# Pairs 5 and 6 in score banks of their own, and pair 5's exps ahead of OH, in an eight-phase attention kernel

## The chip, the cores and the metric

The kernel runs on one Trainium2 chip, on all 8 cores. Each core handles two of the sixteen sequences and loads all the weights itself; the cores exchange nothing. The time is that of the slowest core, in microseconds (us) on the device.

## The reference

`x` is 16 x 128 x 256, the context 16 x 128 x 192, all in float32. Four blocks follow one another:

```
h = layernorm(x);  x = attention(h, h)   + x      # L0: self, 16 heads of 64
h = layernorm(x);  x = attention(h, ctx) + x      #     cross
h = layernorm(x);  x = (u * gelu(gate)) @ Wo + x  #     u, gate = split(h @ Wp)
x = layernorm(attention8x256(x, ctx, mask) + x)   # L1: 8 heads of 256
x = attention(layernorm(x), ctx) + x              # L2: cross
self, cross, feed-forward as in L0                # L3
attention: softmax(q k^T * scale) v @ Wo + bo
```

## The kernel before

The eight blocks are phases 0 to 7 of `KIND`: self, cross, ff, l1, cross, self, cross, ff. The change concerns the five phases of kind self and cross (0, 1, 4, 5, 6). In them the 16 heads go as eight pairs, s = 0 to 7 in the code (the title counts from 1, so "pairs 5 and 6" are s = 4 and 5; from here on the pairs go by s). A pair's tile of scores is 128 x 512: two heads times two sequences.

Every float32 product is made of three passes of a rounded high part and a low part (`three`, L1078 to L1080). ScalarE rounds (weights at L586 into WH, outputs at L618 and L626 into OH), and GpSimd (L518) or VectorE (L945) subtracts to get the low parts WL; VectorE makes OL (L890, L900).

The work of a pair runs: `pair` (projections into psG), `drain_pair` (VectorE, QK), `scores` (TensorE, L1212), `maxima` (VectorE, L849, or L856 for two pairs at once), `exps` (ScalarE, L611, four instructions, each with an accumulator read), `reciprocals` (VectorE, L865), `normalise` (GpSimd, L525; the last pair on VectorE, L872), `turn` (TensorE transposes, L1229), `drain_turned` (VectorE, PT, L877), `weigh` (TensorE, L1244, with V), OH and OL, `output` (TensorE, with Wo, summed over pairs), `last_outputs` for pairs 6 and 7. In phase 0 the context is turned as well (L1182), rounded by ScalarE (`round_context`, L605, L606) and split by VectorE (L832, L833).

The order of each engine is written out by hand in one function per engine; each engine takes its instructions strictly in that order and waits on semaphores. GpSimd has in a cross phase, from the middle on: `normalise(3)`, (4), (5), two weight subtractions, `normalise(6)`.

PSUM has eight banks of 128 x 512: psG (2), psS[0] and psS[1] (2 each), psTM (2: psT and psM). The score tile of a pair lies in the halves of two banks. Before the change pairs 4 and 5 share psTM and pairs 6 and 7 share psS[0]:

```
score_tiles = [psS[0], psS[1], psTM, psS[0], psTM, psTM, psS[0], psS[0]]
score_at = [0, 0, 0, 0, 0, GT, 0, GT]
```

At the start, x and the halves of the first Q and K weights are loaded ahead of the rest; ScalarE rounds the halves (L736, L742), GpSimd subtracts the first halves (L541), VectorE the second (L1060).

Of the kernel before, what the change touches and what calls it, by code (L numbers as in the profile page):

```python
# [19 lines left out]
ALU = mybir.AluOpType  # L20
# [280 lines left out]
def build(nc, t, out):  # L301
    with ExitStack() as ctx:
# [41 lines left out]
        psM = psTM[:, 1, :].rearrange("p (b n) -> p b n", b=B)  # L344

# [8 lines left out]
        half_hi, half_lo = sem("half_hi"), sem("half_lo")  # L354
# [34 lines left out]
        def split_done(i):  # L389
            whole = [(lo_done[e], low_count(e, i)) for e in LO_COLS if has_low(e, i)]  # L390
            return whole + [(half_lo, i + 1)] if i < HALVED else whole
# [8 lines left out]
        score_tiles = [psS[0], psS[1], psTM, psS[0], psTM, psTM, psS[0], psS[0]]  # L400
        score_at = [0, 0, 0, 0, 0, GT, 0, GT]
# [15 lines left out]
        def turned_bank(ph, s):  # L417

            if KIND[ph] == L1:
                return psT[:, :]  # L420
            return psS[0 if s in (6, 7) else 1][:, s % 2, :]

        def weighed_two(n):

            return psT if n else psS[0][:, 0, :]
# [8 lines left out]
        last_banks = [psT[:, 0:D], psS[0][:, 1, 0:D]]  # L434
# [72 lines left out]
        def _(pool):  # L507
# [31 lines left out]
            for i in range(HALVED):  # L539
                pool.wait_ge(half_hi, i + 1)  # L540
                pool.tensor_tensor(half(WL[:, i, :], i, 0), half(raw[:, i, :], i, 0), half(WH[:, i, :], i, 0).bitcast(F32),  # L541
                                   ALU.subtract).then_inc(half_lo, 1)
# [34 lines left out]
        def _(act):  # L577
# [84 lines left out]
            def attention(ph):  # L662
# [3 lines left out]
                for d in range(DOUBLES):  # L666
                    if 2 <= d <= 4:
# [4 lines left out]
                    if ph == 0 and d == 2:  # L672
                        round_context()
                    if d < 4:
                        exps(ph, 2 * d)
                        if ph == 0 and d == 0:
# [60 lines left out]
            act.wait_ge(ident_ready, 2)  # L737
            act.wait_ge(norms_loaded, 16)
            split_x(0)
# [10 lines left out]
        def _(dve):  # L750
# [151 lines left out]
            def layer_end(ph):  # L902
# [16 lines left out]
                else:  # L919
# [3 lines left out]
                    dve.tensor_tensor(XB[:, :, :], psM[:, :, :], XB[:, :, :], ALU.add).then_inc(sum_ready, 1)  # L923
                    dve.wait_ge(sum_ready, sums)

                def merge(b):

                    if KIND[ph] != L1:
                        dve.wait_ge(out_done, outs_before(ph, 7 + b))
                        dve.tensor_tensor(X[:, b, :], last_banks[b], XB[:, b, :], ALU.add).then_inc(merged, 1)  # L930
# [16 lines left out]

            def attention(ph):
                drain_pair(ph, 0)
                drain_pair(ph, 1)  # L950
# [19 lines left out]
                maxima_of_two(ph, 4)  # L970
                reciprocals(ph, 3)
                if ph == 0:
# [85 lines left out]
            for i in range(HALVED):  # L1058
                dve.wait_ge(*rounded(i))
# [411 lines left out]
```

## Time and profile before

| | us |
|---|---|
| median of 3 runs | 311.45 |
| lowest and highest run | 309.83, 311.66 |
| the profiled execution, its time | 307.89 |
| its slowest core (core 2), first to last instruction | 306.0 |
| the other cores' spans | 300.2 to 305.3 |

The page is of core 2. An engine's busy time is the union of its instructions; PE is TensorE's matmuls, DVE is VectorE, ACT is ScalarE, POOL is GpSimd, SP issues the transfers. A matmul's row lasts longer than the time from its start to the next one's start, because matmuls overlap; the distance between starts is what TensorE needs for it.

### The profile page before, as it was taken

How to read it: one execution, taken by the hardware profiler on the slowest of the kernel's cores; microseconds unless marked ns; L12 is line 12 of the kernel's file. 1: busy time of each engine (PE TensorE's matmuls, PEld its weight loads, DVE VectorE, ACT ScalarE, POOL GpSimd, SP SyncE). 2: the span in 40 equal slices, each digit the busy share in tenths (PEclk: the TensorE clock that was granted, in tenths of full speed). 3: DMA queues.
4: the chain of work that ended last, by engine and by line, in shares of the span. 5: the costliest groups of instructions: out<-in, count | busy, mean ns of one | idle time of the engine just before them, and what ended most of it. 6: DMA issues, size and time to landing. Idle time of an engine off the chain costs nothing.

```text
span 306.0 us, 6507 instructions; the slowest of 8 cores (300.2 to 306.0 us)
## 1 busy us (share of the span) xinstructions
PE 297.0 (97%) x2464; PEld 271.5 (89%) x2464; DVE 184.8 (60%) x466; ACT 197.4 (64%) x559; POOL 205.1 (67%) x119
## 2 busy tenths in 40 slices
PE   7899999999999999999999999999999999999996
PEld 7788889888899998899999978899888978889895
DVE  4666553868636444156542977776556587868534
ACT  1587885488865974864653468956686647892331
POOL 0375699557992996697878037898598955699000
PEclk9998999999998988989989999999999999999999
DMA  5999439982278488558454201057724560000001
GB/s 113 218 259 266 129 87 205 168 184 69 86 209 178 71 211 227 158 151 199 126 178 136 77 0 71 22 189 184 227 78 126 137 184 31 1 2 0 2 0 36
DMA packets 28319, 38.21 MB, mean 125 GB/s; under 512 B 2560, under 2 KB 17920, under 8 KB 28160
## 3 DMA queue, kind: packets, MB, share of 16 engines
q1 hardware_dynamic: 28144, 37.77, 47.9%
q8 instruction: 20, 0.33, 0.4%
q14 instruction: 11, 0.09, 0.1%
q10 hardware_dynamic: 144, 0.02, 0.0%
HBM read 37.52 MB, written 0.26 MB: 123 GB/s over the span
## 4 chain that ended last, share of the span: by engine, by line
PE 70%; DVE 13%; POOL 7%; ACT 5%; DMA 3%; issue 1%; SPq 1%; DVEq 0%; ACTq 0%
PE psG L1078 11%; PE psG L1080 10%; PE psG L1079 10%; POOL WL L518 5%; PE psTM L1078 4%; PE psS L1229 4%; PE psTM L1080 4%; PE psTM L1079 4%; PE psS L1212 3%; DMA raw<-in_L_xattn_a_Wk 3%; ACT Pr L611 3%; PE psTM L1212 3%; PE psS L1363 3%; PE psS L1348 3%; PE psS L1244 2%; PE psTM L1244 2%
## 5 line engine op out<-in xcount | busy, mean ns | idle before, releaser
L518 POOL TENSOR_TENSOR WL<-raw,WH 128x1024 fp32r<-128x1024 f32 x65 | 153.8, 2390 | 44.6 <-ACT WH L586 44.6
L586 ACT ACTIVATE WH<-raw 128x1024 fp32r<-128x1024 f32 x66 | 68.6, 1072 | 3.2 <-DMA raw<-in_L_xattn_a_Wv 1.3
L1078 PE MATMUL psG<-hTh,WH 128*128 128x256 f32 x192 | 57.3, 299 | 0.9 <-DVE WL L945 0.5
L525 POOL TENSOR_TENSOR Pr<-Pr,rsum 128x512 f32<-128x512 f32 x39 | 40.6, 1042 | 25.3 <-DVE rsum L865 25.0
L1079 PE MATMUL psG<-hTl,WH 128*128 128x256 f32 x192 | 54.7, 285 | 0.0
L1080 PE MATMUL psG<-hTh,WL 128*128 128x256 f32 x192 | 54.7, 285 | 0.0
L611 ACT ACTIVATE Pr<-psS,negmax 128x128 f32<-128x128 f32 x116 | 41.2, 395 | 11.6 <-DVE negmax L849 11.6
L881 DVE TENSOR_SCALAR QK<-psG 128x512 f32<-128x512 f32 (+1 forms) x48 | 26.7, 557 | 25.5 <-PE psG L1080 23.5
L1078 PEld LDWEIGHTS psG<-hTh,WH 128*128 128x128 f32 x192 | 37.3, 194 | 3.5 <-issue 0.9
L1078 PE MATMUL psTM<-WH,OH 128*128 128x256 f32 x130 | 39.6, 304 | 0.0
L1079 PEld LDWEIGHTS psG<-hTl,WH 128*128 128x128 f32 x192 | 37.4, 195 | 0.0
L1080 PEld LDWEIGHTS psG<-hTh,WL 128*128 128x128 f32 x192 | 37.4, 195 | 0.0
L1079 PE MATMUL psTM<-WL,OH 128*128 128x256 f32 x130 | 37.1, 285 | 0.0
L1080 PE MATMUL psTM<-WH,OL 128*128 128x256 f32 x130 | 37.1, 285 | 0.0
L877 DVE COPY PT<-psS 128x512 f32<-128x512 f32 x40 | 25.9, 680 | 7.7 <-PE psS L1229 7.3
L630 ACT ACTIVATE V<-psG 128x512 f32<-128x512 f32 x28 | 16.8, 600 | 18.1 <-PE psG L1163 13.0
L1078 PEld LDWEIGHTS psTM<-WH,OH 128*128 128x128 f32 x130 | 25.3, 195 | 2.1 <-issue 1.7
L611 ACT ACTIVATION_READ_ACCUMULATOR Pr<-psS,negmax 128x1 f32 x116 | 27.1, 234 | 0.0
L643 ACT ACTIVATE KC<-psG 128x512 f32<-128x512 f32 x20 | 12.0, 598 | 21.9 <-PE psG L1126 21.9
L1079 PEld LDWEIGHTS psTM<-WL,OH 128*128 128x128 f32 x130 | 25.4, 195 | 0.0
L1080 PEld LDWEIGHTS psTM<-WH,OL 128*128 128x128 f32 x130 | 25.3, 195 | 0.0
L1229 PE MATMUL psS<-ident,Pr 128*128 128x128 f32 x160 | 21.3, 277 | 0.5 <-POOL Pr L525 0.5
(133 smaller groups left out, 646.7 us busy)
## 6 DMA issues: line engine op xcount, KB each, us to landing
raw<-in_L_xattn_Wq SPq DMA_DIRECT2D x10, 512.0 KB, 5.1
raw<-in_L_xattn_Wo SPq DMA_DIRECT2D x10, 512.0 KB, 4.6
raw<-in_L_xattn_a_Wo SPq DMA_DIRECT2D x4, 512.0 KB, 13.2
raw<-in_L_xattn_Wk SPq DMA_DIRECT2D x8, 256.0 KB, 4.9
raw<-in_L_xattn_Wk SPq DMA_DIRECT2D x16, 128.0 KB, 4.8
raw<-in_L_xattn_ff_Wp SPq DMA_DIRECT2D x8, 256.0 KB, 4.6
raw<-in_L_xattn_Wv SPq DMA_DIRECT2D x8, 256.0 KB, 4.4
raw<-in_L_xattn_Wv SPq DMA_DIRECT2D x16, 128.0 KB, 5.2
```

The lines of the kernel that those rows point to most:

```text
L518: pool.tensor_tensor(WL[:, i % SLOTS, part], raw[:, i % RAWS, part], WH[:, i % SLOTS, part].bitcast(F32), ALU.subtract).then_inc(lo_done[" ...
L525: pool.tensor_tensor(p4, p4, rsum[:, s % RING, :].unsqueeze(2).to_broadcast([P, 4, P]), ALU.mult).then_inc(p_ready, 1)
L586: act.activation(WH[:, i % SLOTS, :], raw[:, i % RAWS, :], ACT.Copy).then_inc(hi_done, 1)
L611: ins = act.activation(Pr[:, s % RING, h * P:(h + 1) * P], head_scores_of(ph, s, h), ACT.Exp, bias=negmax_of(ph, s, h), accum_out=esum[:, ...
L630: act.activation(V[:, b, n * 512:(n + 1) * 512], psG[use % 2][:, :], ACT.Copy, scale=V_SCALE[ph]).then_inc(g_drained["act"], 1)
L877: dve.tensor_copy(PT[:, s % 2, :], turned_bank(ph, s)).then_inc(pt_ready, 1)
L881: dve.tensor_scalar(to, psG[use % 2][:, 0:cols], Q_SCALE[ph], None, ALU.mult).then_inc(g_drained["dve"], 1)
L1078: pe.matmul(ps, lh, rh, start=start, stop=False, skip_group_check=True)
L1079: pe.matmul(ps, lh, rl, start=False, stop=False, skip_group_check=True)
L1080: return pe.matmul(ps, ll, rh, start=False, stop=stop, skip_group_check=True)
L1212: ins = pe.matmul(score_tiles[s][:, e, at:at + P], QK[part, s % 4, tok], keys, start=True, stop=True)
L1229: ins = pe.transpose(ps[:, h * P:(h + 1) * P], Pr[:, s % RING, h * P:(h + 1) * P], ident[:, :])
```

## The change

Pairs 4 and 5 get score banks of their own (psTM and psS[0]), and each its own `maxima` in place of `maxima_of_two(ph, 4)`. Pairs 6 and 7 move together to psTM. To fit, the turned tiles of pairs 2 and 3 change places in psS[1], those of 6 and 7 go to psTM, the weighed pairs 0 and 1 go to psS[1], 2 to 6 to psS[0]; the sum of the outputs goes to the second bank of psS[0] (`psO`), the last products to psTM. ScalarE runs the exps of pair 4 ahead of OH of pairs 0 and 1 (and, in phase 0, ahead of `round_context`). TensorE's waits change accordingly: scores of 5 wait for the exps of 3, scores of 6 for those of 4 and no longer for OL of pairs 0 and 1; the turn of pair 3 now waits for that OL. At the start, ScalarE splits the second half of x between its roundings of the first halves of Q and K, VectorE in place of GpSimd subtracts K's first half, and VectorE subtracts the second halves between the first two drains.

```diff
psM = psTM[:, 1, :].rearrange("p (b n) -> p b n", b=B)
+        psO = psS[0][:, 1, :].rearrange("p (b n) -> p b n", b=B)
         x_loaded, context_loaded = sem("x_loaded"), sem("context_loaded")
...
         half_loaded = [sem(f"half_loaded{i}") for i in range(HALVED)]
-        half_hi, half_lo = sem("half_hi"), sem("half_lo")
+        half_hi, half_lo = sem("half_hi"), [sem(f"half_lo{i}") for i in range(HALVED)]
         ident_ready = sem("ident_ready")
...
             whole = [(lo_done[e], low_count(e, i)) for e in LO_COLS if has_low(e, i)]
-            return whole + [(half_lo, i + 1)] if i < HALVED else whole
+            return whole + [(half_lo[i], 1)] if i < HALVED else whole
         def half(of, i, h):
...
             return hi_done, i + 1
-        score_tiles = [psS[0], psS[1], psTM, psS[0], psTM, psTM, psS[0], psS[0]]
-        score_at = [0, 0, 0, 0, 0, GT, 0, GT]
+        score_tiles = [psS[0], psS[1], psTM, psS[0], psTM, psS[0], psTM, psTM]
+        score_at = [0, 0, 0, 0, 0, 0, 0, GT]
         def head_scores_of(ph, s, h):
...
                 return psT[:, :]
-            return psS[0 if s in (6, 7) else 1][:, s % 2, :]
+            if s in (6, 7):
+                return psTM[:, s % 2, :]
+            return psS[1][:, (s + 1) % 2 if s in (2, 3) else s % 2, :]
         def weighed_two(n):
-            return psT if n else psS[0][:, 0, :]
+            return psS[0 if n else 1][:, 0, :]
         def weighed_bank(ph, s):
...
             return psS[1][:, 0, 0:GT] if s == PAIRS - 1 else weighed_two(s // 2)[:, s % 2 * GT:(s % 2 + 1) * GT]
-        last_banks = [psT[:, 0:D], psS[0][:, 1, 0:D]]
+        def sum_bank(ph):
+
+            return psO if KIND[ph] in (SELF, CROSS) else psM
+
+        def last_bank(ph, b):
+
+            return (psTM[:, b, 0:D] if KIND[ph] in (SELF, CROSS) else [psT[:, 0:D], psS[0][:, 1, 0:D]][b])
         def product_bank(m):
...
                                    ALU.add).then_inc(xb_ready, 1)
-            for i in range(HALVED):
-                pool.wait_ge(half_hi, i + 1)
-                pool.tensor_tensor(half(WL[:, i, :], i, 0), half(raw[:, i, :], i, 0), half(WH[:, i, :], i, 0).bitcast(F32),
-                                   ALU.subtract).then_inc(half_lo, 1)
+            pool.wait_ge(half_hi, 1)
+            pool.tensor_tensor(half(WL[:, 0, :], 0, 0), half(raw[:, 0, :], 0, 0), half(WH[:, 0, :], 0, 0).bitcast(F32),
+                               ALU.subtract).then_inc(half_lo[0], 1)
             def attention(ph):
...
                 for d in range(DOUBLES):
-                    if 2 <= d <= 4:
+                    if 3 <= d <= 4:
                         round_two(ph, 2 * d - 4)
...
                         round_o(ph, PAIRS - 1)
-                    if ph == 0 and d == 2:
-                        round_context()
                     if d < 4:
                         exps(ph, 2 * d)
+                        if d == 2:
+                            round_two(ph, 0)
+                        if ph == 0 and d == 2:
+                            round_context()
                         if ph == 0 and d == 0:
...
                 act.activation(half(WH[:, i, :], i, 0), half(raw[:, i, :], i, 0), ACT.Copy).then_inc(half_hi, 1)
-            act.wait_ge(ident_ready, 2)
-            act.wait_ge(norms_loaded, 16)
-            split_x(0)
+                if i == 0:
+                    act.wait_ge(ident_ready, 2)
+                    act.wait_ge(norms_loaded, 16)
+                    split_x(0)
             for i in range(HALVED):
...
                     dve.wait_ge(out_done, outs_before(ph, 6))
-                    dve.tensor_tensor(XB[:, :, :], psM[:, :, :], XB[:, :, :], ALU.add).then_inc(sum_ready, 1)
+                    dve.tensor_tensor(XB[:, :, :], sum_bank(ph)[:, :, :], XB[:, :, :], ALU.add).then_inc(sum_ready, 1)
                     dve.wait_ge(sum_ready, sums)
...
                         dve.wait_ge(out_done, outs_before(ph, 7 + b))
-                        dve.tensor_tensor(X[:, b, :], last_banks[b], XB[:, b, :], ALU.add).then_inc(merged, 1)
+                        dve.tensor_tensor(X[:, b, :], last_bank(ph, b), XB[:, b, :], ALU.add).then_inc(merged, 1)
                     dve.wait_ge(merged, B * ph + b + 1)
...
                                           WH[:, i % SLOTS, part].bitcast(F32), ALU.subtract).then_inc(lo_done["dve"], 1)
+            def second_half(i):
+                dve.wait_ge(*rounded(i))
+                dve.tensor_tensor(half(WL[:, i, :], i, 1), half(raw[:, i, :], i, 1), half(WH[:, i, :], i, 1).bitcast(F32),
+                                  ALU.subtract).then_inc(lo_done["dve"], 1)
+
             def attention(ph):
-                drain_pair(ph, 0)
-                drain_pair(ph, 1)
+                for s in range(2):
+                    if ph == 0:
+                        second_half(s)
+                    drain_pair(ph, s)
                 maxima(ph, 0)
...
                 low_parts(STEP_BASE[ph] + 3)
-                maxima_of_two(ph, 4)
+                maxima(ph, 4)
                 reciprocals(ph, 3)
+                maxima(ph, 5)
                 if ph == 0:
...
             split_x(0)
-            for i in range(HALVED):
-                dve.wait_ge(*rounded(i))
-                dve.tensor_tensor(half(WL[:, i, :], i, 1), half(raw[:, i, :], i, 1), half(WH[:, i, :], i, 1).bitcast(F32),
-                                  ALU.subtract).then_inc(lo_done["dve"], 1)
+            dve.wait_ge(half_hi, 2)
+            dve.tensor_tensor(half(WL[:, 1, :], 1, 0), half(raw[:, 1, :], 1, 0), half(WH[:, 1, :], 1, 0).bitcast(F32),
+                              ALU.subtract).then_inc(half_lo[1], 1)
             for ph, kind in enumerate(KIND):
...
                 if i < HALVED and (first or second_half):
-                    pe.wait_ge(*((half_lo, i + 1) if first else (lo_done["dve"], low_count("dve", i))))
+                    pe.wait_ge(*((half_lo[i], 1) if first else (lo_done["dve"], low_count("dve", i))))
                 elif first:
...
                     pe.wait_ge(pt_ready, quad(ph, 0))
-                if s in (3, 4):
-                    pe.wait_ge(exp_done, quad(ph, 0 if s == 3 else 2) + 1)
-                if s == 6:
-                    pe.wait_ge(o_lo, o_use(ph, 1) + 1)
+                if s in (3, 4, 5, 6):
+                    pe.wait_ge(exp_done, quad(ph, {3: 0, 4: 2, 5: 3, 6: 4}[s]) + 1)
                 pe.wait_ge(*drained(USE_AT[("QK", ph, s)]))
...
                     pe.wait_ge(*normed(ph, s + 1))
+                if KIND[ph] != L1 and s == 3:
+
+                    pe.wait_ge(o_lo, o_use(ph, 1) + 1)
                 if KIND[ph] == L1:
...
                 pe.wait_ge(pt_ready, quad(ph, s) + 1)
-                if s in (0, 2):
-
-                    pe.wait_ge(exp_done, quad(ph, s + 3) + 1)
+                if s == 2:
+
+                    pe.wait_ge(exp_done, quad(ph, 5) + 1)
                 if s in (4, 6):
...
                     tok = slice(b * P, (b + 1) * P)
-                    ins = three(psM[:, b, :], OH[:, slot, tok], OL[:, slot, tok], wh[:, cols], wl[:, cols], first and b == 0, last)
+                    ins = three(sum_bank(ph)[:, b, :], OH[:, slot, tok], OL[:, slot, tok], wh[:, cols], wl[:, cols], first and b == 0, last)
                 return ins
...
                             pe.wait_ge(lows, count(ph, n) + 1)
-                        ins = three(last_banks[b], OH[:, n, tok], OL[:, n, tok], wh[:, cols], wl[:, cols], n == 6, n == 7)
+                        ins = three(last_bank(ph, b), OH[:, n, tok], OL[:, n, tok], wh[:, cols], wl[:, cols], n == 6, n == 7)
                     ins.then_inc(out_done, 1)
...
```

## Rows read from the trace of the kernel before

**Rows 1.** The page: busy time, share of the span and instructions of each engine.

```profile
PE 297.0 (97%) x2464; PEld 271.5 (89%) x2464; DVE 184.8 (60%) x466; ACT 197.4 (64%) x559; POOL 205.1 (67%) x119
```

**Rows 2.** The chain of waits, phase 4: start us, us, what.

```profile
190.85 0.68 DVE OL L890
191.53 0.33 DVE QK L881
...
191.95 1.17 DVE PT L877 x2
...
193.36 1.04 POOL Pr L525
194.40 4.68 POOL WL L518 x2
199.08 1.01 POOL Pr L525
...
200.14 0.87 PE psS L1229 x6
```

**Rows 3.** Timeline of VectorE, phase 4: start, us, what, idle before and releaser.

```profile
184.13 0.69 DVE L849 TENSOR_REDUCE negmax<-psTM 128x4 f32<-128x512 f32 x1
...
187.05 1.29 DVE L877 COPY PT<-psS 128x512 f32<-128x512 f32 x2
188.66 1.22 DVE L856 TENSOR_REDUCE negmax<-psTM 128x8 f32<-128x1024 f32 x1 [0.32 <-PE psTM L1212]
```

**Rows 4.** Timeline of ScalarE, phase 4.

```profile
187.27 0.40 ACT L611 ACTIVATE Pr<-psS,negmax 128x128 f32<-128x128 f32 x1
...
189.67 0.60 ACT L618 ACTIVATE OH<-psS 128x512 fp32r<-128x512 f32 x1 [0.96 <-PE psS L1244]
190.16 0.36 ACT L611 ACTIVATE Pr<-psTM,negmax 128x128 f32<-128x128 f32 x1
...
191.53 0.39 ACT L611 ACTIVATE Pr<-psTM,negmax 128x128 f32<-128x128 f32 x1
```

**Rows 5.** Timeline of TensorE, phase 4.

```profile
187.38 1.16 PE L1212 MATMUL psTM<-KC,QK 64*128 64x128 f32 x16
...
190.91 0.28 PE L1080 MATMUL psG<-hTh,WL 128*128 128x256 f32 x1
191.03 1.04 PE L1229 MATMUL psS<-ident,Pr 128*128 128x128 f32 x8
...
196.48 0.28 PE L1080 MATMUL psTM<-WH,OL 128*128 128x256 f32 x1
196.90 1.45 PE L1244 MATMUL psTM<-PT,V 128*64 128x128 f32 x16
...
199.69 0.28 PE L1080 MATMUL psTM<-WH,OL 128*128 128x256 f32 x1
200.14 1.09 PE L1229 MATMUL psS<-ident,Pr 128*128 128x128 f32 x8 [0.17 <-POOL Pr L525]
```

**Rows 6.** The start: chain, issue and landing of K1 (the row with 15.0), ScalarE, TensorE.

```profile
13.43 0.61 DVE QK L881
4.32 2.43 SPq L499 DMA_DIRECT2D raw<-in_L_xattn_a_Wk  x1
raw<-in_L_xattn_a_Wk SPq DMA_DIRECT2D x1, 512.0 KB, 15.0
19.37 1.06 ACT L586 ACTIVATE WH<-raw 128x1024 fp32r<-128x1024 f32 x1
22.63 0.42 PE L1078 MATMUL psG<-hTh,WH 128*128 128x256 f32 x1 [0.48 <-DVE WL L945]
```

**Rows 7.** Timelines of VectorE, ScalarE and TensorE around the context, phase 0.

```profile
27.46 1.29 DVE L877 COPY PT<-psS 128x512 f32<-128x512 f32 x2 [1.33 <-PE psS L1229]
27.43 1.99 ACT L586 ACTIVATE WH<-raw 128x1024 fp32r<-128x1024 f32 x2
30.46 0.60 ACT L618 ACTIVATE OH<-psS 128x512 fp32r<-128x512 f32 x1 [1.04 <-PE psS L1244]
32.80 0.39 PE L1078 MATMUL psG<-hTh,WH 128*128 128x256 f32 x1 [0.43 <-DVE cS L833]
```

**Rows 8.** Timeline of TensorE, phase 5.

```profile
239.58 0.28 PE L1080 MATMUL psTM<-WH,OL 128*128 128x256 f32 x1
240.01 0.44 PE L1244 MATMUL psTM<-PT,V 128*64 128x128 f32 x4 [0.15 <-ACT V L630]
```

## The prediction

> **What bounds the kernel now.** I read the page first, then the chain of waits, then the engines' timelines around each place where the chain leaves TensorE. The page says that TensorE is busy for 297.0 of 306.0 us [rows 1]. So the change can give back at most the few tenths here and there in which TensorE stands, and it can take as much as it puts into those places.
>
> The chain shows where these places are. In a cross phase (I follow phase 4; the same stretch, with the same durations to 0.05 us, stands in the chain for phases 1, 4 and 6, three times) it leaves TensorE at `low_two(0)` and runs: OL of pairs 0 and 1 on VectorE, drain of QK 7, the two PT copies of pairs 2 and 3, `normalise(5)` on GpSimd, two weight subtractions of 4.68 us together, `normalise(6)`, and only then the turn of pair 6 at 200.14 [rows 2]. Every piece follows the one before it within 0.3 us. GpSimd and VectorE in their written order, not scores or exps, decide when TensorE may turn pair 6. TensorE shows it: from product to transposes takes 0.12 us where nothing is awaited (190.91 to 191.03), but 0.45 at 199.69 to 200.14; before the weighing of pair 4 it takes 0.42 (196.48 to 196.90), and the 16 weighings of pairs 4 and 5 take 1.37 to the next start [rows 5] against some 1.05 elsewhere. That is up to 0.3 + 0.3 + 0.3 = 0.9 us of standing per cross phase. The two self phases have no such GpSimd stretch; each has one wait before weighing pair 4, for ScalarE's drain of V, 0.3 us with the usual handover in it (in phase 5 the row names 0.15 of it) [rows 8]. Phase 0 has besides a wait of 0.48 for K1's low part [rows 6] and one of 0.43 for the turned context [rows 7].
>
> **The change, part by part.**
>
> *Banks of their own for pairs 4 and 5, single maxima.* Now one maximum of 1.22 us at 188.66 covers both pairs, 0.12 us after their 16 matmuls, and the exps of pair 4 start at 190.16, behind OH [rows 3 to 5]. After the change the maximum of pair 4 waits for its own eight matmuls, but VectorE is still copying PT of pairs 0 and 1 until 187.05 + 1.29 = 188.34 [rows 3]. Start 188.3; a single maximum takes 0.69 [rows 3], end 188.99; exps from 189.03. That is 1.1 us earlier for pair 4. The two single maxima occupy VectorE for about what the double one did: nothing.
>
> *Exps of pair 4 ahead of OH.* Four exps take 191.53 - 190.16 = 1.37 us of ScalarE [rows 4]. OH therefore starts at 189.03 + 1.37 = 190.40, where it started at 189.67 [rows 4]: 0.73 later, end 191.00. Its reader `low_two(0)` started at 190.85 [rows 2], held not by OH (ended at 190.27) but by the drain of QK 6. Now it waits for OH: 191.00 + 0.06 = 191.06, **0.21 us later**. VectorE is in order, so behind this wait stand drain of QK 7, reciprocals of 4, PT of 2 and 3, reciprocals of 5; behind those GpSimd's `normalise(5)`, both subtractions and `normalise(6)`. The whole chain of rows 2 had no gap over 0.3 us, and the gaps are handovers, not slack; the 0.21 arrives at the turn of pair 6. Exps of pair 5 end 0.6 us earlier (189.03 + 1.37 + 0.50 for OH + 1.37 = 192.3 against 192.9), but the reciprocals of pair 5 stand behind the PT copies, which end at 191.95 + 1.17 = 193.12, so this buys nothing. Price in a cross phase +0.21; bounds: 0 if OH is taken up as fast as QK 6 permits now, +0.4 if ScalarE comes to the exps 0.2 late. Three cross phases: **+0.6** (0 to +1.2).
>
> *New wait before the turn of pair 3* (bank of weighed 0 and 1 must be read by `low_two(0)`). OL ends at 191.06 + 0.68 = 191.74; TensorE would get there at 191.03 + 0.5 = 191.5 [rows 5]. It stands 0.3 us. Queued behind: scores 6 and 7, weighing of 2 and 3. But TensorE had up to 0.9 us of standing before the turn of pair 6, so this fits in there: 0 in the sum, 0.3 each (0.9) if that cover is gone. In self phases a V product of some 1.4 us lies ahead of that turn, so nothing waits.
>
> *The moved banks* (sum in the second bank of psS[0], weighed pairs 2 to 6 in its first, turned 6 and 7 and the last products in psTM) change addresses, not counts or durations. Scores of pair 5 now wait for the exps of pair 3, last started at 187.27 and over by 187.8; scores 5 come at about 187.38 + 0.55 = 187.9 [rows 4, 5]. 0, up to 0.2 in each of five phases if it tips over.
>
> *Phase 0, context.* `round_context` also moves behind exps of pair 4. There ScalarE is rounding two weights until 27.43 + 1.99 = 29.42, and VectorE copies PT until 27.46 + 1.29 = 28.75, maximum until 29.4 [rows 7]. Exps 29.42 to 30.80, so OH starts at 30.80 and not 30.46 [rows 7]: 0.34 later, and with it context high, context low and the context's drain, which TensorE already waits for at 32.80 [rows 7]. No slack: **+0.34**; what follows (turns, scores, maxima, exps, drain of V, weighing of 4) is chained to TensorE. Bounds 0.1 to 0.6.
>
> *Phase 0, start.* K's first low half goes to VectorE, x's second half is split before K is rounded, and the second low halves go between drains. Scores of pair 0 no longer stand behind the drain after K's second half, 0.61 us [rows 6]. That is up to 0.6 us early. But K1 is issued at 4.32 and lands 15.0 us later, at 19.3; ScalarE rounds it at 19.37, VectorE subtracts, and TensorE is already standing for it, till 22.63 [rows 6]. Whoever comes 0.6 us earlier waits 0.6 us longer. Value **0**; bound -0.6 on a core whose K1 lands early.
>
> *Self phase 5.* Exps of 4 and 5 are earlier, but OH of pairs 2 and 3, exps of 6 and 7 and the drain of V are where they were; the wait at 240.01 stays [rows 8]. **0**.
>
> Sum: 0.63 + 0.34 + 0 = **+1.0 us** on the profiled execution, span 306.0 to 307.0, its time 307.9 to 308.9. The median of the runs, 311.45, is 3.6 us above the profiled one; the same step on it gives 312.4.
>
> **Rivals.**
> A. *The standing is removed.* If the maximum and exps of pairs 4 and 5 were what the later waits descend from, the earlier exps (1.1 and 0.6 us) would empty ScalarE earlier, OH and OL of pairs 2 and 3 would follow, and TensorE would not stand before weighing 4 and 5. For it: OH of 2 and 3 indeed comes off ScalarE late. Against: the turn of pair 6 ends on GpSimd [rows 2]. Removing two of the three waits in three phases, 1.8 us, would need GpSimd earlier too; with the start's 0.6 it is -2.4, 309.0. Everything (2.7 + 0.48 + 0.43) would be -3.6, 307.8. The Trainium skill, "Perfetto Trace Analysis", section "Matmuls", says that independent matmul groups should rotate through PSUM banks so that emptying one overlaps the next; pairs 4 and 5 shared two banks, so by that rule this rival is the one to expect. The trace agrees for the maximum (it could start 0.35 us earlier) and not for the chain.
> B. *Slower.* The place is `low_two(0)` and the turn of pair 3. If the maximum of pair 4 starts later than 188.3 by one VectorE instruction of the size of a maximum, 0.69, OH, OL, VectorE's queue and GpSimd's chain move by 0.21 + 0.69 = 0.9 in each cross phase and by 1.0 in phase 0: 2.7 + 1.0 = +3.7, 315.2. It passes 1% when each of these places loses over 0.8. Against: VectorE is free from 188.34 to 188.66 now [rows 3].
> C. *It does nothing.* OH meets VectorE in time and the context's delay is swallowed by a later wait: 311.4.
>
> **How the numbers follow.** Forecast (+0.3 to +1.6) 0.58; A 0.20, of which 0.08 beyond 1%; C 0.14; B 0.08. Runs of one kernel lie between 309.83 and 311.66, so about 1% (3.1 us) is what can be told from no change. Range: A's 309.0 with the upper part of it kept, and the forecast's upper bounds 1.2 + 0.6 + 0.9 = 2.7 on 311.45 make 309.3 to 314.2; B's 315.2 and the rest of A stay out, under 2 in 10. Faster by over 1% 0.08 (A's tail), slower 0.09 (B, and bounds adding up), within 0.83.
>
> **What would show it.** In the profile after, in phases 1, 4 and 6: exps of pair 4 about 1.1 us earlier against the scores of pair 4, OH behind them, `low_two(0)` naming ScalarE's OH as releaser, 0.2 later; the turn of pair 6 still after `normalise(6)`, with a longer wait of TensorE; the turn of pair 3 0.3 us late. In phase 0: first scores up to 0.6 us earlier, the wait for K1 longer, and the product after the context later by 0.3 against the scores of pair 4. I am wrong if `normalise(6)` comes earlier against the scores of pair 4, if a core keeps the start's gain, or if TensorE's standing before pair 6 shrinks.

## The result, and the profile after

The changed kernel takes 310.84 us (median of 20 runs, 309.25 to 318.35), the kernel before, measured beside it, 309.54 (20 runs): ratio 1.0037, 95% interval 1.0019 to 1.0055. The medians are of all runs and differ by 1.30 us; the ratio leaves out slow runs, in which one die's cores had a lower clock (after: 318.35 and 311.98). It is worth +1.15 us (+0.6 to +1.7), where the prediction worked out +1.0; its 312.4 came from adding this to 311.45, the median of three runs, which lies 1.9 us above that of twenty. That the two values of the difference agree so well is partly luck: their parts, below, agree less.

The profiled execution after takes 311.21 us, its slowest core (core 1) spans 309.4 at a granted TensorE clock of 0.949, the others 303.4 to 308.7 at 0.953 to 0.981. The page, engine by engine, beside [rows 1]:

```profile
PE 299.6 (97%) x2464; PEld 275.1 (89%) x2464; DVE 184.3 (60%) x472; ACT 197.0 (64%) x559; POOL 204.6 (66%) x118
```

VectorE has six instructions more and GpSimd one less, and neither works longer; TensorE has the same instructions, and its 2.6 us more go with a lower clock (0.949 on this core, 0.969 on core 2 before). Of the 3.4 us by which this span exceeds that of before, 1.1 lie ahead of the first turn of x and 0.6 in phases 2 and 3, which the change does not touch, so the stretches are compared one by one. In core 1's **phase 4** every distance is counted from the first scores of pair 4, here at 190.50, and at 187.38 in [rows 5]. Timelines of VectorE, ScalarE, TensorE and GpSimd (start us, us, what, idle before and releaser):

```profile
191.38 0.68 DVE L860 TENSOR_REDUCE negmax<-psTM 128x4 f32<-128x512 f32 x1
192.06 0.66 DVE L860 TENSOR_REDUCE negmax<-psS 128x4 f32<-128x512 f32 x1
194.19 0.69 DVE L901 TENSOR_TENSOR OL<-psS,OH 128x512 fp32r<-128x512 f32 x1
```

```profile
192.09 0.37 ACT L619 ACTIVATE Pr<-psTM,negmax 128x128 f32<-128x128 f32 x1 [0.26 <-DVE negmax L860]
193.47 0.61 ACT L626 ACTIVATE OH<-psS 128x512 fp32r<-128x512 f32 x1
```

```profile
190.50 0.71 PE L1228 MATMUL psTM<-KC,QK 64*128 64x128 f32 x8
191.05 0.61 PE L1228 MATMUL psS<-KC,QK 64*128 64x128 f32 x8
195.02 0.63 PE L1248 MATMUL psS<-ident,Pr 128*128 128x128 f32 x4 [0.27 <-DVE OL L901]
203.41 1.09 PE L1248 MATMUL psTM<-ident,Pr 128*128 128x128 f32 x8 [0.42 <-POOL Pr L534]
```

```profile
196.63 1.04 POOL L534 TENSOR_TENSOR Pr<-Pr,rsum 128x512 f32<-128x512 f32 x1 [0.22 <-DVE rsum L876]
197.63 4.73 POOL L527 TENSOR_TENSOR WL<-raw,WH 128x1024 fp32r<-128x1024 f32 x2
202.31 1.05 POOL L534 TENSOR_TENSOR Pr<-Pr,rsum 128x512 f32<-128x512 f32 x1
```

Exps of pair 4 start 1.59 us after those scores instead of 2.78: 1.2 earlier. OH starts after 2.97 instead of 2.29, OL (`low_two(0)`) after 3.69 instead of 3.47: 0.22 later. The turn of pair 3 waits 0.27 for that OL. `normalise(6)` still runs behind both subtractions, and the turn of pair 6 names it with 0.42 where [rows 5] had 0.17; it comes after 12.91 instead of 12.76. From one turn of x (the transposes that open a phase) to the next, phase 4 takes 32.21 us (median of the cores), where it took 32.08; phase 5 takes 42.38, where it took 42.39.

**The start** is where the traces part. From the first turn of x to the scores of pair 4, the eight cores need 18.6 to 18.9 us before (20.2 and 20.8 on two whose K1 was late); after, two cores take 18.0 and 18.2, one 18.6, and the other five 19.7 to 21.8. Three of these five (cores 3, 4 and 6, 21.2 to 21.8) show the same rows. Core 4, which had 18.6 and now has 21.5, VectorE after:

```profile
10.88 0.69 DVE L961 TENSOR_TENSOR WL<-raw,WH 128x512 fp32r<-128x512 f32 x1
12.03 0.69 DVE L892 TENSOR_SCALAR QK<-psG 128x512 f32<-128x512 f32 x1 [0.47 <-PE psG L1098]
12.64 2.58 DVE L961 TENSOR_TENSOR WL<-raw,WH 128x512 fp32r<-128x512 f32 x1
15.14 0.68 DVE L892 TENSOR_SCALAR QK<-psG 128x512 f32<-128x512 f32 x1
```

GpSimd and TensorE of that core:

```profile
12.30 2.36 POOL L527 TENSOR_TENSOR WL<-raw,WH 128x1024 fp32r<-128x1024 f32 x1 [4.88 <-ACT WH L594]
```

```profile
13.35 0.71 PE L1228 MATMUL psS<-QK 64*128 64x128 f32 x8
15.87 0.72 PE L1228 MATMUL psS<-QK 64*128 64x128 f32 x8 [1.80 <-DVE QK L892]
```

Its windows (length; busy us and instructions of PE, PEld, DVE, ACT, POOL; then the granted clock, DMA share, GB/s):

```profile
13.00:17.00 4.00, 2.20 (x24) 1.76 (x23) 3.78 (x4) 0.55 (x3) 1.66 (x1) 1.00 1.02 298
17.00:21.00 4.00, 4.00 (x24) 4.00 (x23) 1.01 (x2) 4.00 (x16) 2.02 (x1) 0.57 0.92 202
21.00:25.00 4.00, 4.00 (x36) 3.36 (x35) 3.24 (x6) 2.69 (x9) 3.23 (x3) 1.00 0.92 251
```

The same instruction, K's second half, takes 2.58 us instead of 0.69. It began 0.34 us after GpSimd's first large subtraction and ended 0.56 after it. The second drain stands behind it on VectorE, the scores of pairs 0 and 1 stand 1.8 us, and then TensorE, which had stood for 1.8 of the 4 us from 13 to 17, runs at 0.57 of its clock, mostly its lower level of 1.2 GHz, from 17 to 21. Before, core 4's VectorE did both second halves ahead of the drains:

```profile
9.64 1.29 DVE L1060 TENSOR_TENSOR WL<-raw,WH 128x512 fp32r<-128x512 f32 x2
```

GpSimd's large subtraction came at 13.43, and TensorE ran both pairs' scores without a stop and kept most of its clock until 21 us:

```profile
12.59 1.57 PE L1212 MATMUL psS<-QK 64*128 64x128 f32 x16
17.00:21.00 4.00, 4.00 (x34) 3.35 (x34) 2.86 (x6) 3.54 (x10) 4.00 (x2) 0.94 0.93 220
21.00:25.00 4.00, 4.00 (x26) 3.67 (x26) 1.87 (x4) 2.96 (x17) 4.00 (x4) 0.81 0.95 251
```

The stretched subtraction ends with GpSimd's, whenever it began. In the profiles of the five kernels with the new start and no remedy (this one and experiments 2, 4, 5 and 6) VectorE comes to it 21 times while GpSimd's is under way. It takes 2.57 to 2.63 us where it began 0.28 to 0.34 behind GpSimd's (15 times) and 1.11 to 2.39 where it began later, and it ends 0.54 to 0.56 us after GpSimd's every time: as if its own work began only when GpSimd was done. The Trainium skill, "SBUF — State Buffer", section "Who interferes with whom", says that a VectorE instruction with both inputs in SBUF contends with a GpSimd instruction that reads SBUF, and that the order of issue decides who waits. The traces agree in both directions: in the profile after, on core 5 VectorE's subtraction came first (14.43, 0.68 us) and GpSimd's, at 14.49, took 2.84 instead of 2.36.

**The first scores.** The prediction let pair 0's scores come up to 0.6 us earlier, since they would no longer stand behind K's second half. That wait was a property of core 2, from which the rows were read: K's halves had landed late there, VectorE subtracted the second at 12.74, and the scores came 6.99 us after the turn of x (6.34 on core 5). On the other six cores TensorE came straight from the projections and waited for nothing. Their first scores came after 5.51 to 5.53 us before and, where nothing disturbs the new start, after 5.65: 0.13 later, not earlier.

### The profile page after: what moved, and what is told of

Same layout as the page of the kernel before. It is cut to its first block, busy times and chain, and to the rows that moved or that the text cites. A ratio compares the mean times of both kernels' runs of the same rounds, so it can differ in the third digit from the quotient of the medians.

```text
span 309.4 us, 6517 instructions; the slowest of 8 cores (303.4 to 309.4 us)
## 1 busy us (share of the span) xinstructions
PE 299.6 (97%) x2464; PEld 275.1 (89%) x2464; DVE 184.3 (60%) x472; ACT 197.0 (64%) x559; POOL 204.6 (66%) x118
## 4 chain that ended last, share of the span: by engine, by line
PE 67%; DVE 15%; POOL 9%; ACT 5%; DMA 1%; issue 1%; DVEq 0%; ACTq 0%
PE psG L1096 10%; PE psG L1097 9%; PE psG L1098 9%; POOL WL L527 7%; PE psS L1263 4%; ACT Pr L619 3%; PE psS L1228 3%; PE psTM L1096 3%; PE psTM L1098 3%; PE psTM L1097 3%; PE psS L1382 2%; DVE PT L888 2%; PE psTM L1248 2%; POOL Pr L534 2%; PE psTM L1228 2%; PE psS L1248 2%
## 5 line engine op out<-in xcount | busy, mean ns | idle before, releaser
L619 ACT ACTIVATE Pr<-psS,negmax 128x128 f32<-128x128 f32 x96 | 34.0, 383 | 15.2 <-DVE negmax L860 15.2
L619 ACT ACTIVATE Pr<-psTM,negmax 128x128 f32<-128x128 f32 x80 | 28.2, 377 | 1.5 <-DVE negmax L860 1.4
L1096 PE MATMUL psTM<-WH,OH 128*128 128x256 f32 x80 | 23.6, 295 | 0.0
L888 DVE COPY PT<-psS 128x512 f32<-128x512 f32 x30 | 19.5, 678 | 5.9 <-PE psS L1248 5.7
L1098 PE MATMUL psTM<-WH,OL 128*128 128x256 f32 x80 | 22.9, 286 | 0.0
L1097 PE MATMUL psTM<-WL,OH 128*128 128x256 f32 x80 | 22.9, 286 | 0.0
L1263 PE MATMUL psS<-PT,V 128*64 128x128 f32 x320 | 22.4, 281 | 0.3
L619 ACT ACTIVATION_READ_ACCUMULATOR Pr<-psS,negmax 128x1 f32 x96 | 21.4, 223 | 0.0
L1263 PEld LDWEIGHTS psS<-PT,V 128*64 128x64 f32 x320 | 17.1, 137 | 3.4 <-ACT V L638 0.7
L1096 PE MATMUL psS<-WH,OH 128*128 128x256 f32 x64 | 19.8, 309 | 0.0
```

The source lines that it names most:

```text
L619: ins = act.activation(Pr[:, s % RING, h * P:(h + 1) * P], head_scores_of(ph, s, h), ACT.Exp, bias=negmax_of(ph, s, h), accum_out=esum[:, ...
L888: dve.tensor_copy(PT[:, s % 2, :], turned_bank(ph, s)).then_inc(pt_ready, 1)
L1096: pe.matmul(ps, lh, rh, start=start, stop=False, skip_group_check=True)
L1097: pe.matmul(ps, lh, rl, start=False, stop=False, skip_group_check=True)
L1098: return pe.matmul(ps, ll, rh, start=False, stop=stop, skip_group_check=True)
L1263: ins = pe.matmul(ps[e * HD:(e + 1) * HD, b * P:(b + 1) * P], V[:, b, h * HD:(h + 1) * HD], PT[:, s % 2, at:at + P], start=True, stop=True)
```

## The experiments

All ran on chips that grant nearly the full clock, a different one for each batch (experiments 1 to 4, 5 to 8, 9 to 12). The kernel before takes 302.9, 303.0 and 303.5 us there (medians), and the phases can be compared to 0.03 us; ratios are to the kernel before on the same chip. "Clear cores" below are those of a profile on which neither the collision, nor a halved clock, nor a late load shows. At full clock the phases alone make the change slower by 0.16 us in each of three cross phases and 0.6 in phase 0, 1.1 us or a ratio of 1.0036.

**1. The change without its new start.** Old order of ScalarE, VectorE and GpSimd up to the first drains, all else as changed.

```diff
-                for s in range(2):
-                    if ph == 0:
-                        second_half(s)
-                    drain_pair(ph, s)
+                drain_pair(ph, 0)
+                drain_pair(ph, 1)
...
```

> The changed kernel with the start of the kernel before; banks, maxima and the order of ScalarE stay changed. Theory 1 (the loss has three parts: 0.15 in each of three cross phases, about 0.35 at the context in phase 0, and a start that costs some cores 2 us and more because VectorE's subtraction of K's second half meets GpSimd's first large subtraction): the second-half subtractions take 0.69 on all eight cores, phases 4 and 6 take 32.2 as in the changed kernel, the scores of pair 4 in phase 0 lie 18.8 after the first turn of x on cores whose weights land early, and the ratio to before is 1.002 to 1.003. Rival (the start is harmless, all of the loss lies in banks and order): ratio 1.0037 as the whole change.

Measured: 304.22 us, ratio 1.0061 (1.0032 to 1.009). Phases 4 and 6: 32.23 and 32.25. Phase 0 from its first scores: 43.70, which is 0.61 more than in the kernel before (43.09, experiment 7). Scores of pair 4 at 17.88 to 17.89 on four cores and 18.04 on a fifth; at 18.9 to 20.6 on the other three, whose first scores came 6.5 to 8.3 us after the turn of x instead of 5.5. No second half meets GpSimd's large subtraction. The ratio is above the 1.002 to 1.003 that was expected and can't be told from that of the whole change (1.0067, experiment 5). The phases' 1.0036 lies inside its interval, but this run does not show that the old start is faster. Its profile shows where such a kernel can lose time: on its slowest core TensorE stood for 1.9 of the 4 us from 30 to 34 while the DMA engines were busy throughout, and then ran at 0.76 of its clock, which made phase 0 3.2 us longer.

**2. The new start alone**, in the kernel before (the same lines the other way).

> The kernel before with the new start alone. Theory 1: on cores where V0 lands before about 12 us the subtraction of K's second half takes 1.1 to 2.6 us and the scores of pair 4 in phase 0 come some 20.7 to 21.8 after the first turn of x; on the others it takes 0.69 and they come at 18.0 to 18.5; phases 4 and 6 take 32.08 as before; ratio 1.000 to 1.004. Rival (start harmless, or a gain up to 0.6 us): ratio 0.998 to 1.000 and no stretched subtraction.

Measured: 304.52 us, ratio 1.0073 (1.0044 to 1.0102). Phases 4 and 6: 32.07 as before; phase 0 from its first scores 42.93 on clear cores. Scores of pair 4 at 18.03 on clear cores, so the start gains nothing even there; 19.7 and 21.2 on the cores 6 and 2, whose subtraction takes 2.57 and 2.58 us, and 20.1 on core 0, where it takes 1.74 and the clock had halved in the warm-up. The loss is larger than the 1.000 to 1.004 expected. What follows: the start by itself is a loss, and what the cross phases lose belongs to the other part of the change.

**3. GpSimd's first large subtraction held back** until VectorE has both second halves.

```diff
                         pool.wait_ge(*rounded(i))
+                        if i == HALVED:
+                            pool.wait_ge(lo_done["dve"], low_count("dve", HALVED - 1))
```

> The changed kernel, but GpSimd's first large subtraction (V0) waits until VectorE has subtracted both second halves. Theory 1: the collision is gone on all cores (0.69 each), the scores of pair 4 in phase 0 come 18.0 to 18.5 after the first turn of x wherever K1 has landed, TensorE keeps its full clock between 17 and 21 us, ratio 0.999 to 1.002. Rival (the stretch has another cause, such as transfers or ScalarE's writes): the subtraction still takes 2.6 on some cores, ratio 1.0037.

Measured: 303.87 us, ratio 1.0044 (1.0018 to 1.0069), where 0.999 to 1.002 was expected; the expectation left out the 1.1 us of the phases, which are unchanged here. Every second half takes 0.69 or less, on all eight cores. Scores of pair 4 at 18.0 to 18.1 on five cores, 19.3 to 19.5 on the other three (1, 2, 4). Those three have another cause. It is seen on cores 1 and 5 of the profile after, too (here core 1, TensorE and a window):

```profile
8.17 0.94 PE L1192 MATMUL psS<-ident,Z 128*128 128x128 f32 x4 [1.74 <-DVE Z L815]
8.94 3.49 PE L1297 MATMUL psTM<-ident 128*128 128x128 f32 x16
```

```profile
9.00:12.00 3.00, 3.00 (x16) 3.00 (x16) 2.93 (x6) 2.74 (x6) 0.00 (x0) 0.51 0.99 254
```

TensorE stood 1.74 us before it turned x, and then ran the 16 warming matmuls (products of the identity that fill its time) in 3.49 us at 0.51 of its clock instead of in 1.95. The cores on which it happened had stood 1.6 to 2.7 us there (one that stood 1.65 kept its clock), and they are found in kernels with the old start as well (core 1 of experiments 7 and 8). It makes the scores 1.5 us late. Over all profiles it happened on 6 of 56 cores with the old start and on 13 of 56 with the new one. The stand lies ahead of every instruction that the change moves, so that the change has no part in it is likely, but the counts do not show it.

**4. OH and the context first again**, in all phases; banks, single maxima and start as changed.

```diff
-                        exps(ph, 2 * d)
                         if d == 2:
                             round_two(ph, 0)
                         if ph == 0 and d == 2:
                             round_context()
+                        exps(ph, 2 * d)
```

> The changed kernel with OH of pairs 0 and 1, and the context, ahead of the exps of pair 4, as before. Theory 1 (OH late makes the chain VectorE, GpSimd, turn of pair 6 late): scores of 4 to the turn of 6 back from 12.92 to 12.76 in phases 4 and 6, those phases 32.08, phase 0 about 0.35 shorter from the scores of pair 4 on; ratio 1.001 to 1.003. Rival A (earlier exps are worth something, the banks cost something): phases 4 and 6 stay at 32.2 or grow, ratio 1.004 or more.

Measured: 304.27 us, ratio 1.006 (1.0036 to 1.0084). Phases 4 and 6 are 32.07, the turn of pair 6 comes 12.76 after the scores of pair 4, phase 0 is 42.88 on clear cores: in the cross phases exactly the kernel before, in phase 0 0.05 us less than experiment 2. The turn of pair 3 comes after 4.30 (before 4.09, changed 4.53), and it costs nothing. So the order of ScalarE is the whole price of the attention phases, 0.16 us in each cross phase, and neither the banks nor the single maxima give or take anything there. Only the start keeps this kernel slow (1.001 to 1.003 was expected): four of its cores have the subtraction at 2.57 to 2.60 us.

**5. The changed kernel again**, as the level of the second batch.

> The changed kernel itself, on the chip of the other runs of this batch, as their level. From the four runs before on a chip that grants full clock: phases 4 and 6 take 32.23 us each, phase 0 from its first scores to the next turn of x 43.5 to 43.6, ratio to the kernel before 1.004 to 1.008. The theory of the collision (VectorE's second-half subtraction beside GpSimd's first large subtraction) expects on some of the eight cores a 128 x 512 subtraction of 2.5 to 2.6 us in place of 0.69 and scores of pair 4 some 1.5 to 3 us late, and on no core with the first large GpSimd subtraction after 13.5 us. The theory that the start is worth 0 expects the same distance from the first turn of x to the scores of pair 4 on every core, 18.0.

Measured: 305.19 us, ratio 1.0067 (1.0055 to 1.0079). Phases 4 and 6 32.23; phase 0 43.5 to 43.6 on clear cores. Four cores have 2.58 us in K's second half and scores of pair 4 at 19.7 to 21.2, two have the halved clock in the warm-up and 1.25 to 1.34 us. One of the four (core 5) stood as long as the others and kept the full clock afterwards: it has 19.7, the three whose clock fell have 21.2. Windows of core 5 and of core 4 (the clock is the third number from the end):

```profile
17.00:19.00 2.00, 2.00 (x19) 2.00 (x18) 0.95 (x2) 2.00 (x9) 0.08 (x1) 1.00 0.93 333
17.00:19.00 2.00, 2.00 (x11) 2.00 (x11) 0.46 (x1) 2.00 (x9) 0.00 (x0) 0.50 0.90 245
```

The stall is thus 1.65 us of the loss and the clock 1.5. The line drawn at 13.5 us in the expectation is not what decides: core 3's GpSimd started at 12.89 and missed VectorE, which had begun at 12.34, and in experiment 6 core 1's GpSimd started at 13.95 and stretched VectorE's subtraction, begun at 14.49, to 2.39 us.

**6. The old order in phase 0 alone.**

> The changed kernel, with ScalarE's OH of pairs 0 and 1 and the rounding of the context put ahead of the exps of pair 4 again in phase 0 alone. If the order in phase 0 is what costs there, the phase loses the difference between the runs with the new order (43.53 to 43.70 us at full clock) and with the old one (42.88 to 42.93): 0.65 us less than the changed kernel's, while phases 4 and 6 stay at 32.22. The recorded step had 0.34 for it. If the difference came from the banks, phase 0 stays at 43.6.

Measured: 305.25 us, ratio 1.0079 (1.0061 to 1.0097); the time says nothing, since the start's losses cover it (core 1 had both, 22.5). The phase does: 42.88 to 42.91 on clear cores, 0.65 less than changed, with phases 4 and 6 at 32.24. The rows of core 3 show why it is 0.65 and not 0.34. ScalarE with the old order, then with the new one, each from its two roundings on:

```profile
25.77 2.00 ACT L594 ACTIVATE WH<-raw 128x1024 fp32r<-128x1024 f32 x2
28.33 0.60 ACT L626 ACTIVATE OH<-psS 128x512 fp32r<-128x512 f32 x1 [0.57 <-PE psS L1264]
```

```profile
25.16 2.00 ACT L594 ACTIVATE WH<-raw 128x1024 fp32r<-128x1024 f32 x2
27.05 0.36 ACT L619 ACTIVATE Pr<-psTM,negmax 128x128 f32<-128x128 f32 x1
28.43 0.61 ACT L626 ACTIVATE OH<-psS 128x512 fp32r<-128x512 f32 x1
```

With the old order OH starts 2.56 us after the start of the roundings, having waited 0.57 for TensorE's weighing; with the new one 3.27 after, 0.71 later. In [rows 7] it had waited 1.04, where TensorE ran at a lower clock (0.82 from 25 to 30 us), and that wait covered 1.04 of the 1.37 us of four exps: hence the 0.34. A wait of 0.57 covers less. That it is the clock, and not the banks, shows in the kernel before itself: there the wait is 0.99 to 1.13 on all eight cores at the lower clock, and 0.57 on clear cores at full clock (run 7, below, which is the kernel before). In the profiles of before and after the clocks of phase 0 differ on nearly every core; the nearest match, three cores of before and core 0 of after, all at 0.81 from 25 to 34 us, has 18.30 to 18.47 and 18.67 us from the scores of pair 4 to the turn of pair 6: 0.2 to 0.4 more.

**7 and 8. An edit that did nothing, and what it was meant for.** To see whether GpSimd holds the turn of pair 6, its `normalise` was to go between the two subtractions.

> The kernel before, with GpSimd's normalise of pair 6 between the two weight subtractions of its step in place of behind both; nothing else moves. If GpSimd's order is what holds the turn of pair 6 (rows 2), the turn comes as soon as TensorE has done with the output products, 0.3 us earlier in phases 4 and 6 (from 32.07 to about 31.75 each), and the whole kernel gains up to 0.9 us over three cross phases; the second subtraction ends 1.0 us later, which costs only if its reader then waits. If scores and exps are what bound it (rival A of the prediction), the turn stays where it is: 32.07.

> The changed banks and single maxima, with the old start, OH (and the context in phase 0) ahead of the exps of pair 4, and GpSimd's normalise of pair 6 between its two subtractions. If the banks bring nothing once the chain is undone, it equals the run with the kernel before and the same GpSimd order (phases 4 and 6 at about 31.75, ratio 0.997). If the banks were held back only by GpSimd's chain (rival A), phases 4 and 6 come lower than in that run by 0.2 to 0.6 us each.

Measured: 302.77 us, ratio 0.998 (0.9968 to 0.9993), and 302.92 us, 0.9989 (0.9968 to 1.001). The two subtractions belong to two steps, so the edit moved nothing, and phases 4 and 6 are 32.06 to 32.07 in both. Run 7 is therefore the kernel before under another name, and shows that 0.2% can come out of nothing, with an interval that leaves 1 out. Run 8 is the changed banks and single maxima with the old order and start, and equals it: phase 0 from its first scores takes 43.05 on clear cores, 43.09 in run 7.

**9. The same, put where it works**: in cross phases `normalise(6)` ahead of the step's subtraction.

```diff
                     steps = rounding_steps(ph, d - 1)
+                    if d == 3 and KIND[ph] == CROSS:
+                        normalise(ph, 6)
                     low_parts(steps[0])
...
-                    if d == 3:
+                    if d == 3 and KIND[ph] == SELF:
                         normalise(ph, 6)
```

> The kernel before, with GpSimd's normalise of pair 6 really between the two weight subtractions in the three cross phases. (In the run between_before the edit found only one subtraction per step and left the order as it was; that run is a second measurement of the kernel before.) If GpSimd's order holds the turn of pair 6, as the prediction has it, normalise of 6 ends about 2.1 us earlier, the turn follows the output products without the 0.3 us, phases 1, 4 and 6 fall from 36.37, 32.07 and 32.07 by up to 0.3 us each, and the ratio is about 0.997. If something else holds it (rival A), the phases stay. A third outcome: the second subtraction is now 1.0 us later, and if its product waits for it, the phase gains nothing or loses.

Measured: 302.11 us, ratio 0.9963 (0.9936 to 0.999). Phases 4 and 6 fall to 31.69 and 31.68, phase 1 from 36.37 to 36.07. GpSimd and TensorE of core 4, phase 4:

```profile
187.57 2.39 POOL L518 TENSOR_TENSOR WL<-raw,WH 128x1024 fp32r<-128x1024 f32 x1
190.35 1.04 POOL L525 TENSOR_TENSOR Pr<-Pr,rsum 128x512 f32<-128x512 f32 x1 [0.39 <-DVE rsum L867]
191.34 4.74 POOL L518 TENSOR_TENSOR WL<-raw,WH 128x1024 fp32r<-128x1024 f32 x2
```

```profile
193.03 1.03 PE L1231 MATMUL psS<-ident,Pr 128*128 128x128 f32 x8
```

`normalise(6)` is over at 191.39, and the turn of pair 6 has no releaser to name: it comes 0.32 us earlier (12.44 after the scores of pair 4). This shows that the chain of [rows 2] ended on GpSimd and not on scores or exps: the wait that the prediction put at 0.3 us before the turn of pair 6 was worth 0.32.

**10 and 11. The banks, once GpSimd is out of the way**: both have banks and single maxima as changed, the old start, the old order in phase 0 and the edit of 9. Number 10 also has OH first in the other phases, number 11 the exps of pair 4 first, as in the change.

> The changed banks and single maxima, old start, OH ahead of the exps of pair 4, and GpSimd's normalise of pair 6 between the two subtractions. If the banks are worth something as soon as GpSimd no longer holds pair 6 (rival A), phases 4 and 6 are lower than in gp6_before by 0.2 us or more. If not, they are equal to it within 0.03.

> As gp6_oh_first, but in the cross and self phases after the first the exps of pair 4 stay ahead of OH, as in the change. The prediction's chain (OH later, then VectorE's queue, then GpSimd) expects the 0.16 us that the order costs to be hidden where GpSimd has slack: phases 4 and 6 equal to gp6_oh_first within 0.05, the turn of pair 3 still 0.2 us later. If the exps of pair 4 were worth having early, they are lower.

Measured: 301.92 us, ratio 0.9941 (0.9915 to 0.9967), and 302.00 us, 0.9945 (0.9918 to 0.9972). Phases 4, 6 and 1: 31.69, 31.69, 36.07 in number 10, as in 9; 31.70, 31.60, 35.98 in number 11. Something of rival A's gain is there at last, 0.09 us in two of three phases. Both versions are faster than the kernel before, by more than the 0.2% of run 7. The three intervals of 9 to 11 overlap.

**12. Both second halves ahead of the drains**, the rest of the new start kept.

```diff
-                for s in range(2):
-                    if ph == 0:
-                        second_half(s)
-                    drain_pair(ph, s)
+                if ph == 0:
+                    second_half(0)
+                    second_half(1)
+                drain_pair(ph, 0)
+                drain_pair(ph, 1)
```

> The changed kernel, with VectorE's two second-half subtractions both ahead of the first drain again, as before the change; the rest of the new start stays. If the collision with GpSimd's first large subtraction is what the cores with 2.57 us in the second of these pay, no core has it (it starts over 0.9 us earlier, ahead of GpSimd's), and the scores of pair 4 come at 18.0 to 18.2 us after the first turn of x on all cores whose TensorE keeps its clock, 19.4 where it halves in the warm-up. If those cores were late for their K1 or V0 landing, they stay at 19.7 to 21.2.

Measured: 305.53 us, ratio 1.0063 (1.003 to 1.0096). No core has the collision in K's second half (1.29 us for both on six cores, 1.37 and 1.46 on two). Scores of pair 4 at 18.0 to 18.1 on three cores, 19.5 on the two with the halved warm-up, 18.5 to 19.9 on the other three (on the one with 19.9 VectorE's subtraction of K1 takes 1.64 us, as it met a `normalise`); none at 21.2. The mechanism is confirmed, the time did not follow: at this interval a gain of 0.9 us can't be told from none, and the profile's slowest core lost 4.1 us in phase 2, which the change does not touch.

This run brings back something that the new start had removed. With both second halves ahead of the drains, a half that lands late holds up the first scores. With the old start that is so on 19 of 56 cores (first scores after more than 5.7 us, warming matmuls at full clock), in this run on three of eight, and with the halves between the drains on 2 of 48. Loads differ from chip to chip, so these counts are not proof, but the new order seems to have had a gain on cores with late loads, which the collision covered up.

## Why the prediction was right and wrong

The direction and most of the size came out, the mechanism of the cross phases too. What failed is the term for the start, put at nothing with no upper bound, and the level. The context's term was too small.

**Level: wrong by 1.9 us.** "The median of the runs, 311.45, is 3.6 us above the profiled one; the same step on it gives 312.4." The step was +1.0, measured +1.15; its base was a median of three.

**Cross phases: right in mechanism, a little too large.** Each link was found: exps of pair 4 1.2 us earlier (said 1.1), OH 0.68 later (0.73), OL 0.22 later (0.21), `normalise(6)` still last (experiment 9). The turn of pair 6 is 0.15 later, not 0.21, as 0.07 of it was slack behind the PT copies. Three phases: 0.16 each, 0.48 for 0.63.

**Turn of pair 3: right to cost it at nothing.** It comes 0.44 later (said 0.3; 0.27 of it is the named wait). In experiment 4 it is 0.21 later than before and the phase costs nothing; in experiment 11, with GpSimd out of the way, it is 0.44 later and the phase is no longer than in 9.

**Context: half of what it is at full clock.** Said 0.34; 0.65 at full clock (experiment 6), because the cover was TensorE's own slowness. At the profile's clock the nearest match gives 0.2 to 0.4.

**Start: the failed step.** "Whoever comes 0.6 us earlier waits 0.6 us longer. Value **0**; bound -0.6 on a core whose K1 lands early." I followed TensorE to K1 and priced the moved subtraction as an instruction of 0.69 us wherever it stood. It moved from 10.3 us to 12.6 (core 4), into the time in which GpSimd makes V's low part, and took 2.58. Over four kernels with the new start (experiments 2, 4, 5, 6: 32 cores) the scores of pair 4 come at 19.5 us on average and at 21.5 on a run's latest core; over six with the old one (1, 7 to 11: 48 cores) at 18.6 and 20.3. On clear cores it is 18.03 against 17.9. The 0.6 us that was to come early was there only on cores with a late load. The bound should have had +3 at its upper end. By itself the new start measured 1.0073 and 1.006 (experiments 2 and 4), 2.2 and 1.8 us. The trace of before held the warning: on cores 2 and 5 VectorE's subtraction of K1 took 2.12 and 1.98 us where it met a `normalise`, 1.23 on the others.

**Self phase 5: right**, 42.38 both times.

With 0.48 and 0.2 to 0.65 the phases give 0.7 to 1.1 of the measured 1.15, which leaves little for the start on the first chip, while in experiment 5 it is about 0.9 of 2.0 us. The losses do not add up, since the time is that of the slowest core. In the two profiles the slowest core of before had its late load and its scores of pair 4 at 20.8 us, the slowest of after at 20.7, so between these two the start costs nothing, though the mean over the cores rises from 19.2 to 20.0. Another reading is that the first chip gives part of the loss back: core 4 has a clock of 1.00 from 21 to 25 us, where before it had 0.81. But cores 2, 5 and 7, without the stretched subtraction, have 0.98 to 1.00 there too. No run tests either reading; why the start cost so little there stays open.

Rival A (standing removed) fell: the exps were early and nothing followed, as long as GpSimd held pair 6. With that wait gone (experiment 9) the three phases gained 0.30, 0.38 and 0.39 us; no run removed the waits ahead of the weighings. B's price did not occur, and C's conditions did not hold.

## What to carry to other kernels

Before giving an engine an earlier start, ask what the last link of the chain is: here 1.2 us of earlier exps bought nothing, and swapping two instructions on GpSimd bought 0.3 to 0.4 us per phase. Before counting a wait as a gain, look whether every core has it, or only the one whose load was late. When a two-input VectorE instruction is moved, look at what GpSimd does at its new time, on every core, for the landing of a load decides whether they meet. Add a worked-out difference to a level only when that level has many runs, and read it off at the clock at which it will run.

## What the runs showed of the hardware

- A 128 x 512 subtraction on VectorE, 0.69 us alone, took 2.57 to 2.63 us when GpSimd's 2.36 us subtraction had begun 0.28 to 0.34 us before. In all 21 meetings, however late VectorE began, it ended 0.54 to 0.56 us after GpSimd's. GpSimd's took 2.84 when VectorE was first.
- After such a stall, in which TensorE stood about 1.8 us of four, its clock between 17 and 21 us was 0.57 to 0.75 on 11 cores and 1.00 on 4 with the same subtraction (scores of pair 4 at 21.2 to 21.8 against 19.7 us).
- Two programs with the same order of instructions gave a ratio of 0.998 (0.9968 to 0.9993).
